# A selective scan's tiles: the front's two PSUM halves made together in B's bank, and three states of sixteen by VectorE

### Which function is being tuned?

```python
x_dbl = jnp.einsum('bkdl,kcd->bkcl', xs, x_proj_w)
dts, Bs, Cs = jnp.split(x_dbl, [dt_rank, dt_rank + N], axis=2)
dts = jnp.einsum('bkrl,kdr->bkdl', dts, dt_proj_w)
...
def _selective_scan(u, delta, A, Bm, Cm, D, delta_bias):
    delta = jax.nn.softplus(delta + delta_bias[None, :, None])
...
    def step(h, inp):
        ut, dt, bt, ct = inp
        dA = jnp.exp(dt[..., None] * A4)
        h = dA * h + (dt * ut)[..., None] * bt[:, :, None, :]
        y = jnp.einsum('bkdn,bkn->bkd', h, ct)
        return (h, y)
...
    return y + u * D[None, :, None]
```

### What was edited?

`f_ps` gets two banks, and its second is `B_ps`. The two halves of raw dt are multiplied together behind state 3 (before: behind 2 and 4) into the two banks; both absolute values are taken behind state 4 of ScalarE's order (before: 3 and 6), both are rectified behind state 5 (before: 3 and 6), and both softplus stages come behind state 6 (before: 7 and 8). GpSimd makes dt and dt*u behind state 7 (before: 8 and 9). The turned dt*u takes both banks, so its two parts are turned with no copy between. The projection is copied behind state 2 (before: 1). New waits on TensorE keep B's spreading and the front apart in the shared bank. `WAYS` has 12 S, 1 G and 3 V (before: 11, 1 and 4) in another order.

```diff
--- before.py
+++ after.py
@@ -1052,7 +1052,7 @@
     LAG = 5
     ROW_DT, ROW_B, ROW_C, ROWS = 0, 32, 64, 80
 
-    WAYS = "SSSVSGSSSVSVSSVS"
+    WAYS = "SVSSSGSSVSSVSSSS"
     by_scalar = [n for n in range(NS) if WAYS[n] == "S"]
     by_pool = [n for n in range(NS) if WAYS[n] == "G"]
     by_vector = [n for n in range(NS) if WAYS[n] == "V"]
@@ -1089,7 +1089,8 @@
     D_both, Dd = sb("D_both", [P, 2, 2]), sb("Dd", [P, 2, 2, P])
     A = sb("A", [P, DIRS, 2, NS])
 
-    f_ps, B_ps = ps("f_ps", [P, T]), ps("B_ps", [P, T])
+    f_ps = ps("f_ps", [P, 2, T])
+    B_ps = f_ps[:, 1, :]
     b_ps, y_ps = ps("b_ps", [P, 2, 2, T]), ps("y_ps", [P, CH, 2 * P])
 
     weights_zeroed, weights_loaded = sem("weights_zeroed"), sem("weights_loaded")
@@ -1109,6 +1110,11 @@
     dA_made, hC_made, y_summed = sem("dA_made"), sem("hC_made"), sem("y_summed")
     scanned = [sem(f"scanned{half}") for half in range(2)]
     D_summed, skip_added, yo_made = sem("D_summed"), sem("skip_added"), sem("yo_made")
+
+
+
+    RAW_AT = 3
+    early_V = sum(n - 2 <= RAW_AT for n in by_vector)
 
     def turned_upto(tile, n):
 
@@ -1245,9 +1251,8 @@
                 there = ahead(tile, n + 4)
                 if there and there[1] in by_pool:
                     make_bT(*there)
-                if tile.after() and n == 8:
+                if tile.after() and n == 7:
                     make_dt(tile.after())
-                if tile.after() and n == 9:
                     make_du(tile.after())
 
         first = ScanTile(0, 0, 0, NT, T)
@@ -1274,12 +1279,12 @@
             wait(act, xd_made, tile.upto(2, 2))
             wait(act, B_spread, tile.upto(PER_V, -PER_V))
             wait(act, C_stored[tile.j], tile.turns(-16))
-            nc.scalar.activation(xd[:, tile.j, :], f_ps[0:ROWS, :], ACT.Copy).then_inc(xd_copied, 1)
+            nc.scalar.activation(xd[:, tile.j, :], f_ps[0:ROWS, 0, :], ACT.Copy).then_inc(xd_copied, 1)
 
         def absolute(tile, half):
             wait(act, dtraw_made, tile.upto(2, half + 1))
             wait(act, dt_made, tile.upto(1, 0))
-            nc.scalar.activation(spl[:, half, :], f_ps[:, :], ACT.Abs, bias=dtb[:, tile.k, half:half + 1])\
+            nc.scalar.activation(spl[:, half, :], f_ps[:, half, :], ACT.Abs, bias=dtb[:, tile.k, half:half + 1])\
               .then_inc(absed, 1)
 
         def softplus(tile, stage):
@@ -1294,8 +1299,8 @@
             wait(act, du_turned, tile.upto(2, part + 1))
             wait(act, bT_s_made, tile.upto(PER_S, -PER_S))
             wait(act, bT_g_made, tile.upto(PER_G, -PER_G))
-            nc.scalar.activation(duT[:, tile.j, part * 2:part * 2 + 2, :].rearrange("p c d -> p (c d)"), f_ps[:, :],
-                                 ACT.Copy).then_inc(duT_copied, 1)
+            nc.scalar.activation(duT[:, tile.j, part * 2:part * 2 + 2, :].rearrange("p c d -> p (c d)"),
+                                 f_ps[:, part, :], ACT.Copy).then_inc(duT_copied, 1)
 
         def decay(tile, n):
             if n == 0:
@@ -1317,8 +1322,9 @@
                                            scale=BT[:, tile.j, c, n:n + 1])
             ins.then_inc(bT_s_made, 1)
 
-        front = {1: copy_xd, 3: lambda t: absolute(t, 0), 6: lambda t: absolute(t, 1), 7: lambda t: softplus(t, 0),
-                 8: lambda t: softplus(t, 1), 12: lambda t: copy_duT(t, 0), 13: lambda t: copy_duT(t, 1)}
+        front = {2: (copy_xd,), 4: (lambda t: absolute(t, 0), lambda t: absolute(t, 1)),
+                 6: (lambda t: softplus(t, 0), lambda t: softplus(t, 1)),
+                 12: (lambda t: copy_duT(t, 0),), 13: (lambda t: copy_duT(t, 1),)}
 
         def body(tile):
             for n in range(NS):
@@ -1327,12 +1333,13 @@
                 there = ahead(tile, n + 2)
                 if there and there[1] in by_scalar:
                     make_bT(*there)
-                if tile.after() and n in front:
-                    front[n](tile.after())
+                for piece in front.get(n, ()) if tile.after() else ():
+                    piece(tile.after())
 
         first = ScanTile(0, 0, 0, NT, T)
         for n in sorted(front):
-            front[n](first)
+            for piece in front[n]:
+                piece(first)
         decay(first, 0)
         for n in by_scalar:
             if n < 2:
@@ -1347,7 +1354,7 @@
         def rectify(tile, half):
             wait(dve, absed, tile.upto(2, half + 1))
             wait(dve, dA_made, tile.upto(NS, -NS))
-            nc.vector.tensor_scalar(dt[:, tile.j, half, :], f_ps[:, :], dtb[:, tile.k, half:half + 1], 0.0,
+            nc.vector.tensor_scalar(dt[:, tile.j, half, :], f_ps[:, half, :], dtb[:, tile.k, half:half + 1], 0.0,
                                     ALU.add, ALU.max).then_inc(relued, 1)
 
         def copy_BT(tile):
@@ -1355,7 +1362,7 @@
             wait(dve, bT_s_made, tile.upto(PER_S, -PER_S))
             wait(dve, bT_g_made, tile.upto(PER_G, -PER_G))
             nc.vector.tensor_copy(BT[:, tile.j, :, :],
-                                  f_ps[:, 0:CH * ROWS].rearrange("p (c r) -> p c r", r=ROWS)[:, :, ROW_B:ROW_B + NS])\
+                                  f_ps[:, 0, 0:CH * ROWS].rearrange("p (c r) -> p c r", r=ROWS)[:, :, ROW_B:ROW_B + NS])\
               .then_inc(BT_copied, 1)
 
         def make_dBu(tile, n):
@@ -1364,7 +1371,7 @@
             wait(dve, du_made, tile.upto(1, 1))
             wait(dve, scanned[1], tile.upto(NS, n - 1))
             nc.vector.tensor_tensor(b_ps[:, n % 2, :, :], du[:, tile.j, :, :],
-                                    B_ps[:, :].unsqueeze(1).to_broadcast([P, 2, T]), ALU.mult).then_inc(dBu_made, 1)
+                                    B_ps.unsqueeze(1).to_broadcast([P, 2, T]), ALU.mult).then_inc(dBu_made, 1)
 
         def scan(tile, n):
             wait(dve, dA_made, tile.upto(NS, n + 1))
@@ -1390,7 +1397,7 @@
                 wait(dve, yp_loaded, tile.upto(16, 16 - 2 * NT * 16))
                 nc.vector.tensor_tensor(yo[:, :, :], y_ps[:, :, :], yp[:, :, :], ALU.add).then_inc(yo_made, 1)
 
-        front = {3: lambda t: rectify(t, 0), 6: lambda t: rectify(t, 1), 8: copy_BT}
+        front = {5: (lambda t: rectify(t, 0), lambda t: rectify(t, 1)), 8: (copy_BT,)}
 
         def body(tile):
             for n in range(NS):
@@ -1421,32 +1429,33 @@
             if half == 0:
                 wait(pe, u_loaded[tile.j], tile.turns())
                 wait(pe, duT_copied, tile.upto(2, 0))
-            nc.tensor.matmul(f_ps[0:ROWS, :], xp[:, tile.k, half, :], u[:, tile.j, half, :],
+            nc.tensor.matmul(f_ps[0:ROWS, 0, :], xp[:, tile.k, half, :], u[:, tile.j, half, :],
                              start=half == 0, stop=half == 1).then_inc(xd_made, 1)
 
         def raw_dt(tile, half):
             wait(pe, xd_copied, tile.upto(1, 1))
-            wait(pe, relued, tile.upto(2, half))
-            nc.tensor.matmul(f_ps[:, :], dtw[:, tile.k, half, :], xd[ROW_DT:ROW_DT + R, tile.j, :],
+            if half == 1:
+                wait(pe, dBu_made, tile.upto(PER_V, early_V - PER_V))
+            nc.tensor.matmul(f_ps[:, half, :], dtw[:, tile.k, half, :], xd[ROW_DT:ROW_DT + R, tile.j, :],
                              start=True, stop=True).then_inc(dtraw_made, 1)
 
         def turn_B(tile):
-            wait(pe, relued, tile.upto(2, 2))
+            wait(pe, relued, tile.upto(2, 1))
             for c in range(CH):
-                ins = nc.tensor.transpose(f_ps[:, c * ROWS:(c + 1) * ROWS], xd[:, tile.j, c * P:(c + 1) * P],
+                ins = nc.tensor.transpose(f_ps[:, 0, c * ROWS:(c + 1) * ROWS], xd[:, tile.j, c * P:(c + 1) * P],
                                           ident[0:ROWS, 0:ROWS])
             ins.then_inc(B_turned, 1)
 
         def turn_du(tile, part):
+            wait(pe, du_made, tile.upto(1, 1))
             if part == 0:
-                wait(pe, du_made, tile.upto(1, 1))
                 wait(pe, BT_copied, tile.upto(1, 1))
             else:
-                wait(pe, duT_copied, tile.upto(2, 1))
+                wait(pe, dBu_made, tile.upto(PER_V, 0))
             for c in range(2):
                 for half in range(2):
                     at = (part * 2 + c) * P
-                    ins = nc.tensor.transpose(f_ps[:, (c * 2 + half) * P:(c * 2 + half + 1) * P],
+                    ins = nc.tensor.transpose(f_ps[:, part, (c * 2 + half) * P:(c * 2 + half + 1) * P],
                                               du[:, tile.j, half, at:at + P], ident[:, :])
             ins.then_inc(du_turned, 1)
 
@@ -1469,7 +1478,11 @@
             at = by_vector.index(n)
             wait(pe, xd_copied, tile.upto(1, 1))
             wait(pe, dBu_made, tile.upto(PER_V, at))
-            nc.tensor.matmul(B_ps[:, :], sel[ROW_B:ROW_B + NS, at, :], xd[ROW_B:ROW_B + NS, tile.j, :],
+            if at < early_V:
+                wait(pe, duT_copied, tile.upto(2, 2))
+            elif tile.after():
+                wait(pe, relued, tile.upto(2, 4))
```

(6 more changed lines are left out.)

### Where does the old version spend its time?

The page is one execution under the profiler, slowest core; times in us unless marked ns, Lnnn a source line. Parts: engine busy times, 40 slices in busy tenths (PEclk is TensorE's granted clock), DMA queues, the critical chain, the costliest instruction groups (busy, mean ns, idle before and its releaser), DMA issues. The chain is left out here.

```text
span 30791.3 us, 553907 instructions
## 1 busy us (share of the span) xinstructions
PE 25075.7 (81%) x159044; PEld 18840.5 (61%) x159044; DVE 27633.3 (90%) x27883; ACT 24476.4 (79%) x48879; POOL 23476.7 (76%) x10973
## 2 busy tenths in 40 slices
PE   7998878888888888888888888888888888888855
PEld 4666346666666666666666666666666666666644
DVE  6999889999999999999999999999999999999955
ACT  6776458888888888888888888888888888888832
POOL 2111039899999889998889999999998989888832
PEclk8999989999999999999999999999999999999977
DMA  4111433333333333333333333333333333333344
GB/s 154 39 39 41 146 118 109 108 109 109 109 109 108 109 107 108 108 108 107 106 107 109 120 120 119 120 119 118 120 120 117 118 118 119 116 118 119 117 137 136
DMA packets 1633344, 3416.87 MB, mean 111 GB/s; under 512 B 261608, under 2 KB 853992, under 8 KB 1624688
## 3 DMA queue, kind: packets, MB, share of 16 engines
q1 hardware_dynamic: 1609328, 3243.56, 31.3%
q0 software_dynamic: 23552, 168.85, 1.3%
HBM read 2890.26 MB, written 521.67 MB: 111 GB/s over the span
## 5 line engine op out<-in xcount | busy, mean ns | idle before, releaser
L1231 POOL TENSOR_TENSOR sc_hC<-sc_h,sc_Cb 128x1024 f32<-128x1024 f32 x8192 | 19236.4, 2374 | 2560.2 <-DVE sc_h L1380 2548.3
L1380 DVE TENSOR_TENSOR_SCAN sc_h<-sc_dA,sc_h,sc_b_ps 128x512 f32<-128x512 f32 x16256 | 19553.6, 1262 | 702.7 <-ACT sc_dA L1305 674.6
L1305 ACT ACTIVATE sc_dA<-sc_dt,sc_A 128x512 f32<-128x512 f32 x16384 | 10819.7, 714 | 1.9 <-DVE sc_h L1380 1.9
L1316 ACT ACTIVATE sc_bT_s<-sc_duT,sc_BT 128x256 f32<-128x256 f32 x22528 | 9560.8, 500 | 3.2 <-PE sc_b_ps L1464 3.2
L1464 PE MATMUL sc_b_ps<-sc_ident,sc_bT_s 128*128 128x128 f32 x45056 | 7119.7, 298 | 2920.3 <-ACT sc_bT_s L1316 1806.4
L1481 PE MATMUL sc_y_ps<-sc_ident,sc_hC 128*128 128x128 f32 x65536 | 9155.1, 287 | 91.5 <-DVE sc_yo L1391 53.8
L1464 PEld LDWEIGHTS sc_b_ps<-sc_ident,sc_bT_s 128*128 128x128 f32 x45056 | 5243.8, 149 | 6241.9 <-DVE sc_h L1380 3862.8
L1481 PEld LDWEIGHTS sc_y_ps<-sc_ident,sc_hC 128*128 128x128 f32 x65536 | 8116.9, 150 | 438.9 <-issue 293.7
L1366 DVE TENSOR_TENSOR sc_b_ps<-sc_du,sc_B_ps 128x1024 f32<-128x1024 f32 x2048 | 2517.4, 1229 | 485.6 <-PE sc_B_ps L1472 304.5
L1472 PE MATMUL sc_B_ps<-sc_xd,sc_by_rows 16*128 16x512 f32 x4096 | 2334.8, 650 | 587.9 <-DVE sc_b_ps L1366 587.9
L1297 ACT ACTIVATE sc_duT<-sc_f_ps 128x512 f32<-128x512 f32 x1024 | 605.9, 592 | 2077.0 <-PE sc_f_ps L1449 2077.0
(11 more groups left out here) (157 smaller groups left out, 22511.4 us busy)
## 6 DMA issues: line engine op xcount, KB each, us to landing
sc_Cb<-C_scratch SPq DMA_DIRECT2D x4096, 512.0 KB, 3.5
sc_u<-u_scratch SPq DMA_DIRECT2D x512, 512.0 KB, 3.7
y_scratch<-sc_yo SPq DMA_DIRECT2D x512, 512.0 KB, 3.3
sc_yp<-y_scratch SPq DMA_DIRECT2D x256, 512.0 KB, 4.2
u_scratch<-cv_us POOLq DMA_DIRECT2D x32, 2048.0 KB, 7.1
u_scratch<-cv_uc POOLq DMA_DIRECT2D x32, 2048.0 KB, 6.6
ou_ya<-y_scratch SPq DMA_DIRECT2D x128, 512.0 KB, 4.6
ou_yb<-y_scratch SPq DMA_DIRECT2D x128, 512.0 KB, 5.3
```

Source lines behind the costliest of these rows:

```text
L1231: nc.gpsimd.tensor_tensor(hC[:, n % NH, :, :], h[:, n, :, :], Cb[:, piece % NC, n % QS, :].unsqueeze(1).to_broadcast([P, 2, T]), ALU.mult)\
L1305: ins = nc.scalar.activation(dA[:, n % ND, half, :], dt[:, tile.j, half, :], ACT.Exp, scale=A[:, tile.k, half, n:n + 1])
L1316: ins = nc.scalar.activation(bT_s[:, (tile.j * PER_S + at) % 2, c, :], duT[:, tile.j, c, :], ACT.Copy, scale=BT[:, tile.j, c, n:n + 1])
L1380: nc.vector.tensor_tensor_scan(tile.along(h[:, n, half, :]), tile.along(dA[:, n % ND, half, :]), tile.along(b_ps[:, n % 2, half, :]), star ...
```

### What were the times without the change?

| | us |
|---|---|
| time, median of 3 | 30822.31 (30785.92 to 30828.52) |
| the profiled execution's own time | 30792.93 |
| its span | 30791.3 |
| VectorE busy in the span | 27633.3 (90%) |
| ScalarE busy | 24476.4 (79%) |
| GpSimd busy | 23476.7 (76%) |
| TensorE busy, matmuls | 25075.7 (81%) |
| mean granted clock of TensorE | 0.929 of full speed |

### What did the forecast say?

VectorE, busy 45.6 of 48.9 us a tile, was taken as nearest the limit. Savings of 1.23 + 0.7 + 0.3 - 0.1 = 2.1 us over 512 tiles, 1075 us, took 30822 to about 29750 us, within 29300 to 30350.

### Faster or slower?

The edit saved 3.4% of the run time.

The changed kernel takes 29746.92 us (median; 29730.72 to 29766.44), beside 30804.11 us of the kernel before: a ratio of 0.966, 95% interval 0.9645 to 0.9674, so 3.4% faster. The forecast was 29750 us.

The account below looks back on a forecast made before the run.

Parts of the forecast that it names:

- absolute values: VectorE's wait for them ahead of the rectifying: made a state earlier, should lose about 0.7 of 0.90 us a tile.
- spread B: VectorE's wait for the spread B, 0.61 us a tile: on time more often, saving 0.3 us.
- the lighter mix: VectorE in the scan: one of four dBu products goes, 1.23 us a tile; ScalarE's added scaled copy costs 1.7 us.
- ScalarE's 7.0 us of waits: ScalarE's waits on the next tile's front: most expected to vanish, paying for the added scaled copy of 1.7 us.
- the two waits that were named: ScalarE's waits a tile before copying the projection, 2.9 us, and the turned dt*u, 4.1 us; most expected to vanish.
- the way to a slower kernel: TensorE waits for rectifying, GpSimd's products come late: 1.0 us net new waits a tile, about 31300 us; slower 0.08.
- The decays: VectorE's wait for ScalarE's decays, 1.28 us a tile: stays and grows by perhaps 0.1 us, five ScalarE states in a row.
- The sum: Whole tile: 1.23 + 0.7 + 0.3 - 0.1 = 2.1 us saved, times 512 is 1075 us.

### Why the number was right, and where its reasons were not

**The main cause.** The change was forecast at 29750 us for 30822 and measured 29747 for 30804. Each of the 16 states of a tile gets its input by ScalarE's scaled copies (S), GpSimd's (G) or VectorE's product with a spread B (V). Which states are V accounts for the whole gain; the new front (the next tile's projection, dt and dt*u) and the lighter mix (three V for four) together add nothing to it. With only the order of the ways changed in the kernel before (V at 1, 3, 8, 11 for 3, 9, 11, 14), it took 29647 us for 30835; with the change's own string of ways and the old front it took 29741 us, the change 29747. Of the order, the move of the V state 14 to state 1 is the main part: alone it took 976 us off (29845 us), the move of 9 to 8 alone 268 us.

**How that move works.** While VectorE serves a state, ScalarE has no scaled copies for it (four instructions, 1.7 us). At state 14 that hole lay just ahead of ScalarE's two copies of the turned dt*u. ScalarE in the timeline of the kernel before (start, duration; in brackets the idle time before):

```profile
15034.17 1.33 ACT L1305 ACTIVATE sc_dA<-sc_dt,sc_A 128x512 f32<-128x512 f32 x2
15039.26 0.60 ACT L1297 ACTIVATE sc_duT<-sc_f_ps 128x512 f32<-128x512 f32 x1 [3.76 <-PE sc_f_ps L1449]
15039.75 1.32 ACT L1305 ACTIVATE sc_dA<-sc_dt,sc_A 128x512 f32<-128x512 f32 x2
...
15045.56 0.60 ACT L1297 ACTIVATE sc_duT<-sc_f_ps 128x512 f32<-128x512 f32 x1 [2.89 <-PE sc_f_ps L1449]
```

The same place with state 14 given to ScalarE and state 1 to VectorE:

```profile
20010.78 1.71 ACT L1316 ACTIVATE sc_bT_s<-sc_duT,sc_BT 128x256 f32<-128x256 f32 x4 [0.22 <-PE sc_b_ps L1464]
20014.40 0.60 ACT L1297 ACTIVATE sc_duT<-sc_f_ps 128x512 f32<-128x512 f32 x1 [1.91 <-PE sc_f_ps L1449]
...
20018.42 0.60 ACT L1297 ACTIVATE sc_duT<-sc_f_ps 128x512 f32<-128x512 f32 x1 [0.61 <-PE sc_f_ps L1449]
```

In this tile of the kernel before, ScalarE stands 3.76 and 2.89 us for TensorE, 6.65 in all; with the move it stands 1.91 and 0.61. In the kernel before, its room to run ahead is spent on that wait. It then enters the next S states with no lead, and each takes it 2.82 us (decays and scaled copies) where VectorE's scans take 2.45, so VectorE is short of decays one state after another. VectorE in the same tile of the kernel before:

```profile
15032.54 7.13 DVE L1380 TENSOR_TENSOR_SCAN sc_h<-sc_dA,sc_h,sc_b_ps 128x512 f32<-128x512 f32 x6
15041.10 1.23 DVE L1366 TENSOR_TENSOR sc_b_ps<-sc_du,sc_B_ps 128x1024 f32<-128x1024 f32 x1 [1.43 <-PE sc_B_ps L1472]
...
15047.58 2.45 DVE L1380 TENSOR_TENSOR_SCAN sc_h<-sc_dA,sc_h,sc_b_ps 128x512 f32<-128x512 f32 x2 [0.55 <-ACT sc_dA L1305]
15050.49 2.45 DVE L1380 TENSOR_TENSOR_SCAN sc_h<-sc_dA,sc_h,sc_b_ps 128x512 f32<-128x512 f32 x2 [0.46 <-ACT sc_dA L1305]
```

The second line of these shows another cost of a V at 14, this one by TensorE: VectorE waits 1.43 us for the B of state 14. TensorE spreads that B only behind its turning of dt*u, for which it had itself stood:

```profile
15038.40 0.66 PE L1449 MATMUL sc_f_ps<-sc_ident,sc_du 128*128 128x128 f32 x4 [1.83 <-POOL sc_du L1222]
15038.99 2.07 PE L1472 MATMUL sc_B_ps<-sc_xd,sc_by_rows 16*128 16x512 f32 x2
```

With the move, the scaled copies of state 14 stand in the place of ScalarE's wait. We read the hole at state 1 as the room in which ScalarE catches up; giving 14 away and taking 1 were not tried apart. Over some 420 tiles, this move alone takes ScalarE's wait for the turned dt*u from 4.1 to 1.7 us a tile, and VectorE's waits for decays from 1.28 to 0.22, for absolute values from 0.90 to 0.03 and for the spread B from 0.61 to none. These are 2.5 us of VectorE's waits; some 0.5 came back in small ones, and the tile became 2.1 us shorter.

"ScalarE/VectorE/GpSimdE queues are strict FIFO", says the Trainium skill (PSUM — Partial Sum Buffer, Engine vs sequencer instructions). The trace agrees with it: the decay of state 14 needed nothing more than the scans of state 10, which ended near 15035 us by VectorE's timeline (three states' scans from 15032.54 us, 7.13 us long), and yet it started at 15039.75, behind the copy.

**The lighter mix, forecast as 1.23 us less VectorE work.** VectorE's busy time did fall, from 45.4 to 44.0 us a tile. What that is worth depends on the front. With the old front and the new order, giving state 3 from VectorE to ScalarE made the kernel 94 us slower (29741 for 29647): VectorE's waits for decays and absolute values came back with ScalarE's 1.7 us of scaled copies (from 0.24 and 0.04 to 0.99 and 0.80 us a tile). With the new front the same step took 901 us off (29747 for 30648). So the forecast was right that the lighter mix needs the new front, but the two were added up as a gain, and together they cost 100 us beside the new order alone. This is the step that failed.

**The new front, forecast to take away ScalarE's 7.0 us of waits.** Of the two waits that were named 0.5 us is left, but 2.5 us of new waits stand before ScalarE's scaled copies. With the change's ways the front brings nothing, 29747 us beside 29741 with the old front; with a fourth V state it even costs 1001 us (30648 beside 29647). VectorE's waits show the trade at the change's ways: from the old front to the new, those for decays and absolute values fall from 0.99 and 0.80 us a tile to 0.04 and none, and the wait for the sum of y grows from 0.07 to 1.9. The prediction missed that wait; it had named the shared bank's wait for the rectifying only as the way to a slower kernel, priced at 1.0 us net. That wait is there: TensorE stands 1070.5 us over 425 tiles, 2.5 us a tile. The two feed each other through the fixed order: VectorE stands for y and rectifies later, and TensorE stands for the rectifying. With y copied one state later and nothing else changed, they shrink to 0.01 and 0.2 us a tile, and the kernel takes 28940 us, 807 less.

**The decays, forecast to wait 0.1 us more since five S states follow each other.** They wait 1.24 us less. The order of the ways was read only as that risk, and where the V states lie beside the front's waits was not looked at. The order alone took 1.04 us off this wait, 0.86 off the one for the absolute values, and 1188 us off the kernel.

**The sum.** Forecast 2.1 us a tile, measured 48.9 - 47.1 = 1.8 in the stretch and 1057/512 = 2.1 over the whole kernel. By VectorE's rows in the stretch: busy -1.4, decays -1.24, absolute values -0.90, spread B -0.61, the sum of y +1.66, and several small waits that are new, +0.7 together (before its products and its scans). So 4.2 us were saved where about 2.1 was forecast, and 2.4 us of new waits came where none was in the sum. That the two errors cancelled is luck.

**What stays open.** The parts of the new front (the shared bank, dt and dt*u in one go, the later projection copy) were not tried one by one, nor y copied later with the old front. The new front was not run with the old order of ways either, so what it would bring there is not known. Why the sum of y comes late is only read: in TensorE's order it stands behind the turning of GpSimd's state 5, which waits 0.4 us a tile for GpSimd in the changed kernel and did not before. Why a fourth V state at 3 hurts the new front so much is only seen in rows: ScalarE waits 2.7 us a tile for the raw dt, and VectorE 2.7 us for y. By the program, the B of state 3 then also goes through the shared bank ahead of the raw dt, whose second half must wait for VectorE's product of that state; no run separates this.

### What carries over to other kernels?

Where several engines go through a fixed order of work, a state that one of them is let off is slack, and where it lies can count for more than how many there are: here it was lost just ahead of a wait for another stage, and worth 976 us of 30821 once moved. Look where such a state lies beside the waits of each engine that serves it, and try the order alone before the larger rewrite. Two parts that need each other are not thereby a gain together: price them against the kernel that has neither, in the same order. When a change removes listed waits and the time moves less, look for the waits that grew; here one line's place was worth 2.7%.

### What did the runs show of the hardware?

TensorE's granted clock halved after the wait that the shared bank brings, and after other waits of about 2 us too. In the changed kernel TensorE had no matmul from 20024.8 to 20027.3 us, and the stretches around it show (columns PE, PEld, DVE, ACT, POOL, clock):

```profile
20020.00:20024.50 4.50, 3.63 (x32) 3.38 (x32) 2.91 (x3) 4.50 (x11) 4.50 (x3) 1.00 0.21 76
...
20027.30:20029.30 2.00, 1.98 (x2) 0.49 (x2) 2.00 (x2) 2.00 (x4) 2.00 (x1) 0.50 0.93 347
20029.30:20034.10 4.80, 4.80 (x25) 4.78 (x25) 4.67 (x5) 4.80 (x12) 3.20 (x3) 0.52 0.33 109
20034.10:20040.00 5.90, 5.90 (x49) 4.94 (x47) 5.77 (x7) 5.90 (x13) 5.58 (x3) 1.00 0.51 145
```

TensorE's own instructions there:

```profile
20027.32 2.07 PE L1485 MATMUL sc_f_ps<-sc_xd,sc_by_rows 16*128 16x512 f32 x2 [2.50 <-DVE sc_dt L1357]
20029.32 1.97 PE L1473 MATMUL sc_b_ps<-sc_ident,sc_bT_s 128*128 128x128 f32 x8
...
20034.47 1.04 PE L1473 MATMUL sc_b_ps<-sc_ident,sc_bT_s 128*128 128x128 f32 x8
```

The clock is 0.50 of full speed, the 1.2 GHz level of 1.2 and 2.4, behind the wait of 2.50 us, and eight turns take 1.97 us for 1.04. So a wait can cost TensorE more than its own length. Such a fall is not special to the shared bank: in the kernel before, the two matmuls that spread B took 2.07 us behind a wait of 1.83 us for dt*u, and 1.12 us elsewhere in the same tile. With y copied later it is still seen, in one tile about 2 us after a wait of 1.93 us for the copy of y (eight turns in 1.88 us), but the mean clock of that kernel is 0.945 where the change has 0.913. That the clock gate passes either half or all of the clock, and nothing between, is also what the Trainium skill says (TensorE: Matmul & The Clock Gate, Part 1); these rows agree, 0.50 and 1.00, with 0.52 where we read a stretch as holding the step between them.
